# Segment softmax over the running maximum with decaying sums, in a two-layer graph network

## The chip, the cores and the metric

One core of a Trainium2 chip runs the whole program. Its engines are TensorE (PE), VectorE (DVE), ScalarE (ACT), GpSimd (POOL) and SyncE (SP, which issues DMAs). The metric is the program's time on the device in microseconds (us), the median of some runs.

## What is computed

A node table x (100000 x 64), 25000 edges sorted by destination, and edge attributes. The first layer sends messages along the edges and combines them for each destination by a softmax over the edges that end there, per feature:

```python
h = jnp.maximum(_layernorm(x, axis=-1), 0.0)
msg = jax.nn.relu(h[src] + edge_attr @ W_edge) + EPS_MSG
max_per = jax.ops.segment_max(msg, dst, num_segments=N)
exp_s = jnp.exp(msg - max_per[dst])
sum_per = jax.ops.segment_sum(exp_s, dst, num_segments=N)
alpha = exp_s / (sum_per[dst] + EPS_SOFTMAX)
agg = jax.ops.segment_sum(msg * alpha, dst, num_segments=N)
out = agg + h
```

Then come `out @ W1`, a batch norm over all nodes, relu, `@ W2` and a residual. The second layer takes the mean of the neighbours, concatenates, multiplies and adds again.

## The kernel before, in words

The 25000 edges lie in 2 halves of 98 x 128 columns: partitions 0 to 63 hold the 64 features of one half, 64 to 127 those of the other. They are cut into EC = 14 chunks of W = 896 columns. `reg_a` holds the messages of all chunks, `reg_m` the running maximum. `same` is a byte per column: 1 where an edge has the destination of the edge before it.

The stages follow each other: node pass 1 (49 chunks; layer norm, Gram matrix of all nodes in PSUM), sources (14 chunks; messages, and the running maximum by a scan over `same` and the product in PSUM, L1239), softmax (14 chunks), destinations (14 chunks, corrections to the Gram matrix), statistics, node pass 2 (49 chunks), and the edge pass (28 chunks) in which the rows with edges are made and scattered over the output.

The softmax stage is VectorE's program from L1263 on. First 14 scans run backward over `reg_m` (L1269), chunk 13 first, so that each edge has the maximum of its whole segment. Then, per chunk, software-pipelined over three steps: subtraction (L1278), on ScalarE the exponential into PSUM (`exponent`, L995), on VectorE the sum scan (L1285), the weighting (L1288) and the weighted sum scan (L1293), on ScalarE logarithm and exponential of its negative (`logarithm` L1002, `inverse` L1008), on VectorE a Newton step (L1309, L1312) and the product (L1321), on TensorE seven transposes (`turn_agg`, L779), and on ScalarE 14 copies of 64 columns scaled by a flag that keeps only segment ends (`end_rows`, L1015). At the half's border the last column is linked by a product with `swap` (L762, L768, L770) and two one-column operations (L1299).

What sets the order around it: each engine works through its own program, and semaphores are waited for by counts. GpSimd gathers x_src, then x_dst (L412, 196 indirect DMAs each), waits for `agg_rows` chunk by chunk to put the aggregates into `agg_tab` (L438), gathers them by source (L412), and then patches the output (L455), for which it waits for the edge pass. SyncE's program after the source stage is: load two destination chunks (L593), 50 stores of zeros into `agg_tab` (L574), the bias broadcast (L599), wait for `agg_made` of all chunks, then the loads and stores of the destination stage:

```python
with e.Fori(0, ZEROS) as i:
    zero(i)
e.dma_start(bias_sb[:, :].rearrange("p (t d) -> p t d", d=D),
            b_out.rearrange("(a t d) -> a t d", a=1, t=1).to_broadcast([P, 8, D])).then_inc(bias_in, 16)
e.wait_ge(agg_made, EC)
```

## Time and profile before

| | |
|---|---|
| median of 3 runs | 1404.74 us (1399.15 to 1405.38) |
| profiled execution, its own time | 1394.16 us |
| its span, first to last instruction | 1392.4 us |
| mean granted clock of TensorE | 0.873 |
| VectorE busy | 1144.0 us (82%) |
| GpSimd busy | 992.3 us (71%) |
| TensorE busy | 981.5 us (70%) |
| ScalarE busy | 858.9 us (62%) |
| DMA | 277.57 MB, 199 GB/s in the mean |

Busy shares are means over stages with different limits; what counts is which wait ends last in a stage. A timeline row gives start, duration, engine, line, operation, output and inputs with their shape, and in brackets the idle time before it and what ended it. "SPq" rows are DMA issues of SyncE. A granted clock of 1.00 is 2.4 GHz, 0.50 is 1.2 GHz.

### The profile page before, as it was taken

To read this page: it belongs to the slowest core of one execution; us is meant where nothing else is said; L and a number is where in the kernel's file an instruction comes from. 1 tells how busy PE (TensorE), PEld (TensorE's weight loads), DVE (VectorE), ACT (ScalarE), POOL (GpSimd) and SP (SyncE) were. 2 spreads that over 40 slices of the span, in tenths; PEclk is the share of its full clock that TensorE was granted. 3 is DMA by queue.
4 is the path that set the end of the run, shared out by engine and by line. 5 is a ranking of instruction groups with operands and counts; after the bars stand their busy time and mean duration, and the time that the engine had idled before them with its cause. 6 is when DMAs were issued, how large, how long until landed. Compare 5 with 4: busy or idle time off the path is not lost. (4 is left out here: it accounts for less than half of the span.)

```text
span 1392.4 us, 23066 instructions
## 1 busy us (share of the span) xinstructions
PE 981.5 (70%) x6779; PEld 797.5 (57%) x6779; DVE 1144.0 (82%) x1292; ACT 858.9 (62%) x2161; POOL 992.3 (71%) x1052
## 2 busy tenths in 40 slices
PE   1766766677111223558999999999997888988871
PEld 1655656555001112446777777777775667777761
DVE  4999999688999997966888888888885688888870
ACT  2888888455068887745666666666664455555530
POOL 4777777677876777777777767777776077777775
PEclk9999999899555555668999999999998899999985
DMA  5888888997894114673656666677665455545420
GB/s 131 263 288 285 279 283 271 284 237 217 339 408 151 52 52 134 197 236 99 204 197 207 205 200 225 218 234 243 229 232 187 133 154 168 170 149 177 153 65 16
DMA packets 148047, 277.57 MB, mean 199 GB/s; under 512 B 51448, under 2 KB 81502, under 8 KB 147870
## 3 DMA queue, kind: packets, MB, share of 16 engines
q1 hardware_dynamic: 113278, 227.11, 48.3%
q0 software_dynamic: 34720, 49.90, 13.1%
q8 instruction: 20, 0.33, 0.1%
q14 instruction: 29, 0.24, 0.0%
HBM read 156.48 MB, written 121.97 MB: 200 GB/s over the span
## 5 line engine op out<-in xcount | busy, mean ns | idle before, releaser
L852 PEld LDWEIGHTS psum<-w_sb,yb 128*128 128x128 f32 x2352 | 279.5, 195 | 78.5 <-issue 70.2
L852 PE MATMUL psum<-w_sb,yb 128*128 128x64 f32 x2352 | 292.1, 278 | 18.7 <-DVE x1b L1467 15.6
L455 POOL DMA_INDIRECT out_dram<-reg_m,put_idx x196 | 195.3, 997 | 107.9 <-issue 94.3
L1067 ACT ACTIVATE yb<-psum,vecs 128x1024 f32<-128x1024 f32 (+1 forms) x154 | 179.2, 1164 | 117.2 <-PE psum L809 112.9
L412 POOL DMA_INDIRECT gb<-in_x_dram,dst_idx x196 | 200.4, 1022 | 69.2 <-issue 61.6
L438 POOL DMA_INDIRECT agg_tab<-reg_m,put_idx x196 | 196.7, 1003 | 62.4 <-issue 62.4
L412 POOL DMA_INDIRECT gb<-in_x_dram,src_idx x196 | 185.5, 946 | 74.0 <-issue 59.4
L412 POOL DMA_INDIRECT gb<-agg_tab,src_idx x196 | 185.7, 948 | 64.0 <-issue 59.4
L712 PE MATMUL psum<-hb 128*128 128x129 f32 x784 | 105.1, 289 | 81.4 <-DVE hb L1207 81.4
L881 PE MATMUL psum<-wa_blk,h1t 128*128 128x128 f32 x980 | 151.2, 286 | 0.2 <-ACT h1t L1074 0.2
L712 PEld LDWEIGHTS psum<-hb 128*128 128x128 f32 x784 | 95.8, 199 | 92.5 <-DVE hb L1207 80.4
L881 PEld LDWEIGHTS psum<-wa_blk,h1t 128*128 128x128 f32 x980 | 127.3, 195 | 36.5 <-ACT h1t L1074 36.5
L779 PE MATMUL psum<-ident,yb 128*128 128x128 f32 x98 | 24.5, 428 | 143.7 <-DVE yb L1321 143.7
L942 ACT ACTIVATE sq<-xc 128x64 f32<-128x64 f32 x392 | 94.3, 242 | 35.7 <-DVE xc L1174 34.9
L1481 DVE TENSOR_REDUCE st<-sq 128x16 f32<-128x1024 f32 (+1 forms) x77 | 89.7, 1165 | 29.3 <-ACT sq L1086 29.3
L809 PE MATMUL psum<-reg_a,w_dup 64*128 64x512 f32 x392 | 111.8, 647 | 1.4 <-ACT yb L1067 1.4
L779 PEld LDWEIGHTS psum<-ident,yb 128*128 128x128 f32 x98 | 19.0, 223 | 148.6 <-DVE yb L1321 106.1
L1492 DVE SCALAR_TENSOR_TENSOR hb<-xc,psum 128x1024 f32<-128x1024 f32 (+1 forms) x77 | 90.3, 1173 | 7.4
L1467 DVE TENSOR_TENSOR reg_a<-psum,reg_a 128x512 f32<-128x512 f32 x98 | 67.2, 686 | 29.1 <-PE psum L852 29.1
L944 ACT ACTIVATE sq<-xc 128x512 f32<-128x512 f32 (+1 forms) x77 | 56.7, 736 | 51.6 <-DVE xc L1174 51.6
L1086 ACT ACTIVATE sq<-xc 128x1024 f32<-128x1024 f32 (+1 forms) x77 | 78.2, 1015 | 14.5 <-DVE xc L1475 10.8
L1207 DVE SCALAR_TENSOR_TENSOR hb<-xc,psum 128x1024 f32<-128x1024 f32 (+1 forms) x63 | 74.9, 1189 | 7.8 <-DVE psum L1186 3.1
(187 smaller groups left out, 2167.4 us busy)
## 6 DMA issues: line engine op xcount, KB each, us to landing
reg_a<-in_x_dram SPq DMA_DIRECT2D x98, 512.0 KB, 5.9
ht_node<-reg_m SPq DMA_DIRECT2D x49, 512.0 KB, 3.5
reg_a<-ht_node SPq DMA_DIRECT2D x49, 512.0 KB
agg_tab<-zeros SPq DMA_DIRECT2D x50, 500.0 KB, 8.9
out_dram<-reg_a SPq DMA_DIRECT2D x48, 512.0 KB, 3.0
xb<-x_src SPq DMA_DIRECT2D x28, 448.0 KB, 5.0
xb<-x_dst SPq DMA_DIRECT2D x28, 448.0 KB, 3.5
x_src<-gb POOLq DMA_DIRECT2D x14, 448.0 KB, 5.8
```

Of the source, the lines that this page charges most:

```text
L412: e.indirect_dma_start(gb[c % 2][:, t * D:(t + 1) * D], None, table, bass.IndirectOffsetOnAxis(ap=idx[:, tile_cols(c, t)], axis=0),).then_ ...
L438: e.indirect_dma_start(agg_tab, bass.IndirectOffsetOnAxis(ap=put_idx[:, tile_cols(c, t)], axis=0), reg_m[:, c * W + t * D:c * W + (t + 1) ...
L455: e.indirect_dma_start(out, bass.IndirectOffsetOnAxis(ap=put_idx[:, tile_cols(c, t)], axis=0), dest_x1[c % 4][:, t * D:(t + 1) * D], None, ...
L712: e.matmul(ps_g[:, 0:P + 1], hb[ch.s][:, j, 0:P], hb[ch.s][:, j, :], start=(first and j == 0), stop=False, skip_group_check=True)
L809: mm = e.matmul(ps_z[:, a, 0:n * P], w1_dup[a * D:(a + 1) * D, :], h[a * D:(a + 1) * D, :], start=True, stop=True)
L852: mm = e.matmul(w_bank(ch, u)[:, (2 * j + a) * D:(2 * j + a + 1) * D], yb[u][:, (a * 4 + j) * P:(a * 4 + j + 1) * P], w2_sb[:, :], start=T ...
L881: mm = e.matmul(o, h1t[u][:, j * P:(j + 1) * P], wa_blk[:, :], start=False, stop=(j == n - 1), skip_group_check=True)
L942: e.activation(sq[:, t * D:(t + 1) * D], xc[ch.s][:, t * D:(t + 1) * D], ACT.Square, accum_out=st[ch.s][:, 1, t:t + 1])
L1067: e.activation(yb[u][:, :].rearrange("p (a q) -> p a q", a=2)[:, :, 0:n * P], ps_z[:, :, 0:n * P], ACT.Relu, bias=shift_c, scale=scale_c). ...
L1086: e.activation(sq[:, 0:n], xc[ch.s][:, 0:n], ACT.Square).then_inc(l_squared, 1)
L1481: e.tensor_reduce(st[ch.s][:, 1, 0:ch.tiles], tile_rows(sq, ch), AX.X, ALU.add).then_inc(l_ssq, 1)
L1492: e.scalar_tensor_tensor(out=hb[ch.s][:, 0:ch.pairs, 0:P], in0=pair_rows(xc[ch.s], ch), scalar=0.0, in1=across(ch, ps_rstd2), op0=ALU.max, ...
```

## The change

The backward scans go. The softmax runs over the running maximum itself: the exponential is taken of message minus running maximum, and wherever the maximum grows, the sums so far are multiplied by a decay, exp(old maximum - new maximum), which takes the place of the 0-or-1 flag `same` in both sum scans. At the begin of a segment the decay has to be 0: its argument gets -1e30 there. TensorE forms this argument in PSUM, per chunk in two pieces (512 and 384 columns): minus identity times `reg_m`, plus a bf16 product with two rows of -1e30 or 0 (`begin`), plus identity times `reg_m` one column earlier. ScalarE takes its exponential into `decay`. The rows of `begin` go through a table in DRAM (`begin_tab`), as the flags do, and come back in pieces of 2 x 896 per chunk, in four buffers: chunks 0 to 3 ahead of the first source load, chunks 4 to 13 behind the bias load in SyncE's program, each behind the decay product that frees its buffer. The sums move from `reg_m` to `e_sum`, the PSUM banks change, and the Gram matrix of node pass 1 is copied out of its bank ahead of the softmax and added back behind the destination stage. ScalarE's tables are loaded by hand: one set with square root at the start and behind the softmax, one with both exponential and logarithm for the softmax. VectorE keeps the subtraction, now one chunk ahead and before the product of the chunk before.

The diff, cut to its core:

```diff
+        begin = [b[:, :].bitcast(BF16) for b in (*ht, *h1t)]
+        e_sum = [hin[n][:, 0:W] for n in range(2)]
+        decay = [x1b[n][:, 0:W] for n in range(2)]
...
+        ps_arg, ps_exp, ps_inv = (psum[:, n:n + 2, :].rearrange("p a b -> p (a b)")[:, 0:W] for n in (2, 4, 6))
+        ps_link = ps_arg[:, 0:2]
+        ps_link_max = psum[:, 7, 511:512]
+        arg_pieces = ((0, 4 * P), (4 * P, W))
...
+            diagonal(minus[:, :], 0, fill=-1.0)
...
+            for base, step in ((D - 1, -1), (0, 1)):
+                e.wait_ge(const_made, made)
+                note(e.affine_select(out=half_sel[:, :], in_=half_sel[:, :], compare_op=ALU.is_ge, fill=0.0,
+                                     base=base, pattern=[[step, P]], channel_multiplier=-step * D))
...
             def keep_flags():
...
+                e.wait_ge(flags_made, 5)
+                for a in range(2):
+                    e.dma_start(begin_tab[a, 1:HALF + 1].rearrange("(t p) -> t p", p=P), begins[0:HT, a, :])\
+                        .then_inc(begin_put, 16)
...
+            def load_begins(c):
+                first = 1 if c == 0 else 0
+                e.dma_start(begin[c % 4][0:2, first:W], begin_tab[:, c * W + first:(c + 1) * W])\
+                    .then_inc(begin_in[c % 4], 16)
...
                 if at(-1) and at(0) is None:
+                    e.wait_ge(begin_put, 32)
+                    for c in range(4):
+                        load_begins(c)
                     for c in range(2):
                         load_source_x(Chunk(SOURCES, 2, 0, c))
                         load_attrs(Chunk(SOURCES, 2, 0, c))
...
                         b_out.rearrange("(a t d) -> a t d", a=1, t=1).to_broadcast([P, 8, D])).then_inc(bias_in, 16)
+            for c in range(4, EC):
+                e.wait_ge(decay_arg, c - 3)
+                load_begins(c)
             e.wait_ge(agg_made, EC)
...
             e.wait_ge(run_made, EC)
...
+            e.wait_ge(gram_kept, 2)
+            e.matmul(ps_link_max, swap[:, :], reg_m[:, BORDER], start=True, stop=True).then_inc(link_ps, 1)
+
+            def max_ready(c):
+                if c == 0:
+                    e.wait_ge(msg_made, EC - 1)
+                if c == EC - 1:
+                    e.wait_ge(msg_made, EC)
+                    e.wait_ge(max_linked, 2)
+
+            def decay_args(c):
+
+                max_ready(c)
+                wait_past(e, decay_made, c)
+                e.wait_ge(begin_in[c % 4], (c // 4 + 1) * 16)
+                for a, b in arg_pieces:
+                    skip = 1 if c == 0 and a == 0 else 0
+                    m = c * W + a
+                    e.matmul(ps_arg[:, a:b], minus[:, :], reg_m[:, m:c * W + b],
+                             start=True, stop=False, skip_group_check=True)
+                    e.matmul(ps_arg[:, a:b], half_sel[0:2, :], begin[c % 4][0:2, a:b],
+                             start=False, stop=False, skip_group_check=True)
+                    mm = e.matmul(ps_arg[:, a + skip:b], ident[:, :], reg_m[:, m + skip - 1:c * W + b - 1],
+                                  start=False, stop=True, skip_group_check=True)
+                mm.then_inc(decay_arg, 1)
+
+            def turn_agg(c):
+                e.wait_ge(agg_made, c + 1)
+                wait_past(e, agg_rows, c)
+                for j in range(EJ):
+                    mm = e.transpose(ps_agg[:, j * P:(j + 1) * P], agg_t[c % 2][:, j * P:(j + 1) * P],
+                                     ident[:, :])
+                mm.then_inc(agg_turned, 1)
 
             def bring_sums():
 
...
+                e.wait_ge(decay_made, EC)
                 e.wait_ge(e_summed, EC)
...
+                e.matmul(ps_link[:, 0:1], swap[:, :], e_sum[(EC - 1) % 2][:, W - 1:W], start=True, stop=True)\
+                    .then_inc(link_ps, 1)
                 e.wait_ge(a_summed, EC)
                 e.matmul(ps_link[:, 1:2], swap[:, :], reg_a[:, BORDER], start=True, stop=True).then_inc(link_ps, 1)
 
...
+            decay_args(0)
+            for c in range(EC + 2):
+                if c + 1 < EC:
+                    decay_args(c + 1)
+                if c >= 2:
+                    turn_agg(c - 2)
+                if c == EC - 1:
                     bring_sums()
...
-            run(e, EDGES, turn_agg, lead=2)
...
+            e.preload_act_table_set("sqrt_and_others")
             e.wait_ge(const_made, CONSTS)
...
+            def exponent(c):
+                e.wait_ge(exp_arg, c + 1)
+                wait_past(e, a_summed, c)
+                e.activation(ps_exp, e_sum[c % 2], ACT.Exp).then_inc(exp_made, 1)
+
+            def decays(c):
+                e.wait_ge(decay_arg, c + 1)
+                wait_past(e, a_summed, c - 1)
+                e.activation(decay[c % 2], ps_arg, ACT.Exp).then_inc(decay_made, 1)
+
+            def logarithm(c):
+
+                e.wait_ge(e_summed, c + 1)
+                if c == EC - 1:
                     e.wait_ge(sums_linked, 2)
...
+                e.activation(xc[c % 2][:, 0:W], e_sum[c % 2], ACT.Ln, bias=soft_eps).then_inc(inv_guess, 1)
+
+            def inverse(c):
+
+                wait_past(e, agg_made, c)
+                e.wait_ge(inv_guess, c * 2 + 1)
+                e.activation(ps_inv, xc[c % 2][:, 0:W], ACT.Exp, scale=-1.0).then_inc(inv_guess, 1)
+
+            def end_rows(c):
+
+                e.wait_ge(agg_turned, c + 1)
                 for t in range(ET):
...
+                    at = c * ET + t
                     act = e.activation(reg_m[:, at * D:(at + 1) * D], ps_agg[:, t * D:(t + 1) * D], ACT.Copy,
                                        scale=seg_end[:, at:at + 1])
                 act.then_inc(agg_rows, 1)
 
...
+            e.preload_act_table_set("natural_log_exp_and_others")
             e.wait_ge(msg_made, EC)
-            run_flat(EDGES, soften, lag=2)
+            decays(0)
+            for c in range(EC + 2):
+                if c < EC:
+                    exponent(c)
+                if 1 <= c <= EC:
+                    logarithm(c - 1)
+                if c + 1 < EC:
+                    decays(c + 1)
+                if 1 <= c <= EC:
+                    inverse(c - 1)
+                if c >= 2:
+                    end_rows(c - 2)
+
+            e.preload_act_table_set("sqrt_and_others")
...
+            e.tensor_scalar(begins[0:HT, :, :], goes_on[0:HT, :, :], -1.0, FAR_BELOW, ALU.add, ALU.mult)\
+                .then_inc(flags_made, 1)
+            e.memset(begin[0][:, 0:1], 0.0).then_inc(flags_made, 1)
...
+            e.tensor_copy(gram_sb[:, :], ps_g[:, 0:P]).then_inc(gram_kept, 1)
+            e.tensor_copy(sum_c, ps_g[:, P:P + 1]).then_inc(gram_kept, 1)
             e.wait_ge(link_ps, 1)
             e.wait_ge(border_set, 2)
...
+            e.tensor_tensor(edge_max, ps_link_max, link_both, ALU.mult).then_inc(max_linked, 1)
             e.wait_ge(run_made, EC)
             e.wait_ge(max_linked, 1)
-            for c in reversed(range(EC)):
-                m = reg_m[:, c * W:(c + 1) * W][:, ::-1]
-                wait_past(e, max_made, EC - 1 - c)
-                e.tensor_tensor_scan(m, same[:, c * W + 1:(c + 1) * W + 1][:, ::-1], m,
-                                     edge_max if c == EC - 1 else reg_m[:, (c + 1) * W:(c + 1) * W + 1],
-                                     ALU.mult, ALU.max).then_inc(max_made, 1)
-            e.wait_ge(max_made, EC)
...
+            e.tensor_tensor(reg_m[:, BORDER], reg_m[:, BORDER], edge_max, ALU.max).then_inc(max_linked, 1)
+
+
+            def running_sums(c):
+                a = reg_a[:, c * W:(c + 1) * W]
+                e.wait_ge(decay_made, c + 1)
+                e.wait_ge(exp_made, c + 1)
+                if c:
+                    e.wait_ge(e_summed, c)
+                if c >= 2:
+                    e.wait_ge(newton_a, c - 1)
+                e.tensor_tensor_scan(e_sum[c % 2], decay[c % 2], ps_exp, e_sum[1 - c % 2][:, W - 1:W] if c else 0.0,
+                                     ALU.mult, ALU.add).then_inc(e_summed, 1)
+                e.wait_ge(e_summed, c + 1)
                 e.scalar_tensor_tensor(out=ps_exp, in0=a, scalar=MSG_EPS, in1=ps_exp, op0=ALU.add, op1=ALU.mult)\
                     .then_inc(weighted, 1)
...
+                e.wait_ge(weighted, c + 1)
+                if c:
+                    e.wait_ge(a_summed, c)
+                e.tensor_tensor_scan(a, decay[c % 2], ps_exp, reg_a[:, c * W - 1:c * W] if c else 0.0,
+                                     ALU.mult, ALU.add).then_inc(a_summed, 1)
+
+            def argument(c):
+                e.wait_ge(msg_made, c + 1)
+                if c >= 2:
+                    e.wait_ge(newton_b, c - 1)
+                if c == EC - 1:
+                    e.wait_ge(max_linked, 2)
+                e.tensor_tensor(e_sum[c % 2], reg_a[:, c * W:(c + 1) * W], reg_m[:, c * W:(c + 1) * W], ALU.subtract)\
+                    .then_inc(exp_arg, 1)
+
+            def link_sums():
+                e.wait_ge(a_summed, EC)
+                e.wait_ge(link_ps, 3)
+                for n, column in enumerate((e_sum[(EC - 1) % 2][:, W - 1:W], reg_a[:, BORDER])):
+                    e.scalar_tensor_tensor(out=column, in0=ps_link[:, n:n + 1], scalar=link_up, in1=column,
+                                           op0=ALU.mult, op1=ALU.add).then_inc(sums_linked, 1)
+
+            def newton(c):
+
+                g, total = ps_inv, e_sum[c % 2]
+                e.wait_ge(inv_guess, c * 2 + 2)
+                e.wait_ge(e_summed, min(c + 2, EC))
+                e.scalar_tensor_tensor(out=total, in0=total, scalar=SOFTMAX_EPS, in1=g, op0=ALU.add, op1=ALU.mult)\
                     .then_inc(newton_a, 1)
...
+                e.wait_ge(newton_a, c + 1)
+                e.scalar_tensor_tensor(out=g, in0=total, scalar=-2.0, in1=g, op0=ALU.add, op1=ALU.mult)\
                     .then_inc(newton_b, 1)
 
...
+            def aggregated(c):
+                wait_past(e, agg_turned, c - 1)
+                e.wait_ge(newton_b, c + 1)
+                e.wait_ge(a_summed, min(c + 2, EC))
+                if c == EC - 1:
                     e.wait_ge(sums_linked, 2)
...
-            run(e, EDGES, soften, lag=2)
+                e.scalar_tensor_tensor(out=agg_t[c % 2][:, 0:W], in0=ps_inv, scalar=-1.0,
+                                       in1=reg_a[:, c * W:(c + 1) * W], op0=ALU.mult, op1=ALU.mult)\
+                    .then_inc(agg_made, 1)
+
+            argument(0)
+            for c in range(EC + 1):
+                if c < EC:
+                    running_sums(c)
+                if c >= 1:
+                    newton(c - 1)
+                if c + 1 < EC:
+                    argument(c + 1)
+                if c >= 1:
+                    aggregated(c - 1)
+                if c == EC - 1:
+                    link_sums()
...
-            e.tensor_tensor(gram_sb[:, :], ps_g[:, 0:P], blocks[:, :], ALU.mult).then_inc(stat, 1)
-            e.tensor_copy(sum_c, ps_g[:, P:P + 1]).then_inc(stat, 1)
+            e.tensor_tensor(gram_sb[:, :], ps_g[:, 0:P], gram_sb[:, :], ALU.add).then_inc(gram_kept, 1)
+            e.wait_ge(gram_kept, 3)
+            e.tensor_tensor(gram_sb[:, :], gram_sb[:, :], blocks[:, :], ALU.mult).then_inc(stat, 1)
+            e.tensor_tensor(sum_c, ps_g[:, P:P + 1], sum_c, ALU.add).then_inc(stat, 1)
```

## Rows read from the trace of the kernel before

**Rows 1.** Table of stages: microseconds, busy time of each engine, granted clock, DMA share.

```profile
core 0: us, PE busy (x) PEld busy (x) DVE busy (x) ACT busy (x) POOL busy (x), PEclk, DMA share, GB/s
386.00:531.00 145.00, 25.67 (x102) 19.99 (x102) 131.12 (x102) 118.97 (x267) 105.69 (x114) 0.50 0.42 155
630.00:1075.00 445.00, 434.39 (x3144) 343.89 (x3144) 371.22 (x442) 287.54 (x394) 332.37 (x353) 0.98 0.63 207
```

**Rows 2.** GpSimd's timeline: its first scatter into the output.

```profile
1114.35 1.01 POOL L455 DMA_INDIRECT out_dram<-reg_m,put_idx  x1 [36.31 <-issue]
```

**Rows 3.** VectorE's timeline from the last running maximum to the first sum scan.

```profile
353.11 2.08 DVE L1239 TENSOR_TENSOR_SCAN reg_m<-same,reg_m,psum 128x896 f32<-128x896 uint8 x1 [1.92 <-PE psum L749]
...
356.14 2.08 DVE L1269 TENSOR_TENSOR_SCAN reg_m<-same,links,reg_m 128x896 f32<-128x896 uint8 x1
358.26 27.52 DVE L1269 TENSOR_TENSOR_SCAN reg_m<-same,reg_m 128x896 f32<-128x896 uint8 x13
...
389.23 2.02 DVE L1285 TENSOR_TENSOR_SCAN reg_m<-same,psum 128x896 f32<-128x896 uint8 x1 [1.27 <-ACT psum L995]
```

**Rows 4.** VectorE's timeline: sum scans of chunks 1, 2 and 4.

```profile
396.76 2.08 DVE L1285 TENSOR_TENSOR_SCAN reg_m<-same,reg_m,psum 128x896 f32<-128x896 uint8 x1 [1.34 <-ACT psum L995]
...
405.24 1.08 DVE L1278 TENSOR_TENSOR reg_m<-reg_a,reg_m 128x896 f32<-128x896 f32 x1
406.23 2.07 DVE L1285 TENSOR_TENSOR_SCAN reg_m<-same,reg_m,psum 128x896 f32<-128x896 uint8 x1
...
425.49 2.08 DVE L1285 TENSOR_TENSOR_SCAN reg_m<-same,reg_m,psum 128x896 f32 x1
```

**Rows 5.** ScalarE's timeline: exponential of chunk 0.

```profile
388.28 0.92 ACT L995 ACTIVATE psum<-reg_m 128x896 f32<-128x896 f32 x1
```

**Rows 6.** The end of the stage: last sum scan (VectorE), last end rows (ScalarE).

```profile
511.71 2.07 DVE L1285 TENSOR_TENSOR_SCAN reg_m<-same,reg_m,psum 128x896 f32<-128x896 uint8 x1
...
528.17 2.97 ACT L1015 ACTIVATE reg_m<-psum,seg_end 128x64 f32<-128x64 f32 x14 [1.91 <-PE psum L779]
```

**Rows 7.** TensorE's timeline at five places: two bursts from idle, fp32 products, transposes.

```profile
31.77 3.78 PE L712 MATMUL psum<-hb 128*128 128x129 f32 x16 [11.67 <-DVE hb L1207]
...
37.05 2.30 PE L712 MATMUL psum<-hb 128*128 128x129 f32 x16
...
287.22 1.67 PE L744 MATMUL psum<-yb,we_blk 128*128 128x512 f32 x4
...
521.50 1.75 PE L779 MATMUL psum<-ident,yb 128*128 128x128 f32 x7 [3.83 <-DVE yb L1321]
...
625.41 3.39 PE L841 MATMUL psum<-bias_sb,ident 128*128 128x512 f32 x4 [1.86 <-DVE vecs L1421]
```

**Rows 8.** SyncE's issues, the bias load's time to landing, GpSimd's store beside them.

```profile
354.26 65.21 SPq L574 DMA_DIRECT2D agg_tab<-zeros  x50
419.68 1.12 SPq L599 DMA_DIRECT2D bias_sb<-in_L_gnn_b_dram  x1
...
DMA to landing us min/median/max: 22.6/22.6/22.6
...
426.58 0.58 POOL L419 DMA_DIRECT2D x_dst<-gb  x1
...
443.62 0.94 POOL L412 DMA_INDIRECT gb<-in_x_dram,dst_idx  x1 [7.62 <-DMA x_dst<-gb]
```

**Rows 9.** Table of stages, columns as in rows 1: where the zeros' traffic ends.

```profile
426.00:428.00 2.00, 0.46 (x3) 0.06 (x1) 1.97 (x2) 1.50 (x8) 1.70 (x3) 0.50 0.88 326
428.00:430.00 2.00, 0.00 (x0) 0.00 (x0) 1.88 (x2) 1.98 (x9) 1.39 (x3) 0.50 0.13 43
```

**Rows 10.** Instructions by line, 386 to 531 us, then 356 to 386: busy, mean ns.

```profile
L995 ACT ACT_TABLE_LOAD x14 | 18.0, 1283 | 35.5 <-DVE reg_m L1278 30.8 <-DVE reg_a L1293 4.4
L412 POOL DMA_INDIRECT gb<-in_x_dram,dst_idx x106 | 103.0, 971 | 39.6 <-issue 32.0 <-DMA x_dst<-gb 7.6
...
L412 POOL DMA_INDIRECT gb<-in_x_dram,dst_idx x15 | 26.5, 1769 | 4.6 <-issue 4.6
```

111 lines of the change are left out of this document (14 added, 97 removed).

## The prediction

> **What bounds the kernel now.** I read the table of stages first, then GpSimd's timeline at its long wait, then each engine's timeline in the softmax stage. In the table [rows 1] the second node pass (630 to 1075 us) is TensorE's, 434.4 us busy of 445; the softmax stage (386 to 531 us) is VectorE's, 131.1 of 145, at a granted clock of 0.50 on TensorE, 1.2 GHz, the lower of its two levels. GpSimd issues indirect DMAs all through, so it could be the real bound. It isn't: behind its third gather, at 1078, it stands for 36.3 us before the first of its scatters into the output, with which the program ends [rows 2]. That wait ends on the computing engines. So the chain that counts runs over messages, softmax, destinations, node pass, edge pass, and a microsecond moved in the softmax moves the end, as long as GpSimd's 36 us aren't used up from the other side.
>
> Inside the stage, in order of time: the last running maximum starts at 353.11, then come 14 backward scans (one at 356.14, 13 in 27.52 us), two subtractions, and the first sum scan at 389.23 [rows 3]. From there a chunk takes VectorE 9.5 to 9.7 us, sum scan to sum scan (396.76 to 406.23 is 9.47): two scans of 2.08, five operations of about 1.1, hardly a gap [rows 4]. ScalarE is busy 118.97/14 = 8.5 us a chunk [rows 1], two table loads of 1.28 in it [rows 10], and waits for VectorE.
>
> **What the change removes.** The 14 backward scans: 29.6 us on the path [rows 3]. The two table loads a chunk: beside VectorE, so worth nothing there [rows 1, 4]. ScalarE gets one more exponential a chunk (0.92 [rows 5]) for 2.56 of loads: 8.5 - 2.6 + 0.9 = 6.8 us of work in a period of 9.5. The Trainium skill (ScalarE: Activation LUTs, What ACT_TABLE_LOAD costs) gives 2.66 us for a switch with its drain. By it ScalarE would need some 11 us a chunk and be the bound, and the change would take over 1 us off each; the rows show 1.28 us [rows 10] and a ScalarE that has time left, so the sum doesn't use it.
>
> **The steady period.** VectorE keeps the same seven operations; the decays come in as fp32 where the flags were bytes. Scans with a byte operand in SBUF or all in SBUF take the same 2.07 to 2.08 [rows 3, 4], so I keep 2.08. The new order puts the subtraction of the next chunk ahead of the aggregate. Behind it stands a chain: subtraction 1.08, exponential 0.92, then the sum scan, 2.08 in all with the 0.03 that lies between engines (exponential ends 389.20, scan starts 389.23 [rows 3, 5]), against 2.0 to 2.05 for subtraction and aggregate now. In all 9.47 + 0.03 = 9.50 a chunk [rows 4], against (511.71 - 425.49)/9 = 9.58 now [rows 4, 6]. Bounds: 9.4 and 9.9.
>
> TensorE gets, per chunk, 2 x 896 columns of fp32 in two passes, 3584 columns, and 896 of bf16. Price: 4 passes with 2 x 512 and 2 x 384 columns take 1.67 us at the higher level (0.93 ns a column), four of 512 take 3.39 at the lower (1.66 ns) [rows 7]. That is 3.3 or 5.9 us, and 0.4 to 1.5 for the bf16 part, which no row shows (from half an fp32 pass at the high level to a whole one at the low): 3.7 to 7.4. With 1.75 for the seven transposes [rows 7] at most 9.2 a chunk, under 9.5. The first burst after idleness costs 3.78 us where the next like it costs 2.30 [rows 7]; so I take 5.4 for a burst from idle.
>
> **Where the change adds a wait, and what is queued there.** The decay's argument for chunk c needs a two-row piece of `begin_tab`. Chunks 0 to 3 are loaded before the source stage. Chunks 4 to 13 are loaded by SyncE, behind the zeroing of `agg_tab` and the bias load in its program. The profile shows what that means: 50 zero stores are issued from 354.26 over 65.21 us, the bias at 419.68 [rows 8]. The DMA engines are full until about 427.5 (share 0.88 in 426 to 428, 0.13 behind) [rows 9]. The bias takes 22.6 us to land, until 442.3, though the DMA engines are then mostly idle (share 0.13), and a 448 KB store that GpSimd issued at 426.58 comes in at 443.6 only [rows 8, 9].
>
> When would chunk 4 want its piece? Last running maximum ends 355.2; two copies of the Gram matrix and sum, link product, two one-column operations: 356.7; decay product, behind the link product at 356.2, until 361.6; two exponentials, so first sum scan at 363.5 (now 389.23). The second comes 5.25 + 2.07 = 7.3 later, the fifth (chunk 4) at 363.5 + 7.3 + 3 x 9.5 = 399.3. With decay product and exponential ahead, its piece is wanted from about 391. It can't even be issued before 420.8.
>
> What is queued behind this wait: on TensorE the transposes of chunk 1; on ScalarE the wait for decays(4) holds inverse(2) and end_rows(1); on VectorE newton(2) waits for inverse(2), so all three stand from about 395 on.
>
> **When it ends.** Bounds for the landing: 430 (the zeros drained, and two microseconds to land) and 443.6 (the store that GpSimd issued in the same crowd). I take 442.5, with the bias, since the piece stands behind it in the same queue and the store of [rows 8] shows that what is issued in that crowd isn't in before it. The Trainium skill (DMA: Bandwidth & Descriptors, How many engines (k)) says that a copy from SyncE runs on the lowest-numbered k engines, k dividing both slowest dimensions. By it the bias, if k = 1, and the two-row piece, k = 2, share engine 0 and its ring: 442.5 again, not 430.
>
> From 442.5: decay product 5.4 (447.9), decays(4) 0.95 (448.85), inverse(2) 0.95 (449.8), newton 2.2 (452.0), subtraction 1.1, exponential 0.95: sum scan of chunk 4 at 454.1, now 425.49 [rows 4]: +28.6. Nine periods at -0.08: -0.7. Tail: from the last sum scan (511.71) to the last end row (528.17 + 2.97) it is 19.4 us [rows 6]. The link of the sums moves behind Newton and aggregate of chunk 12, some 2.5 later, and the two table loads behind it (2.56) go: 0. Small edits outside, my estimates: four more DMA issues ahead of the first source load, each less than the 1.12 of the bias [rows 8], I take 0.35 (+1.4), a float operation more at the start (+0.4), two table loads less there, one of 1.28 on the path (-1.3); one add more on the Gram matrix (+0.3). Sum: 28.6 - 0.7 + 0.8 = +28.7, rounded 28.5.
>
> What is late next: the destination stage starts 28 us later. GpSimd then is well ahead (its puts run from 556 to 815 whoever comes). Its gathers even gain: during the backward scans one takes 1.77 us against 0.97 [rows 10], 15 of them, some 12 us; and that only lengthens its wait in [rows 2]. So nothing gives the time back.
>
> Profiled execution: 1394.16 (span 1392.4), 10.6 under the median of the runs, 1404.74, which it should keep. 1394.2 + 28.5 = 1422.7; on the median 1433.
>
> **Rivals.** (a) The piece isn't held by the bias: it lands at 430, all is 12.5 us less, +16, 1421. For it: the DMA engines are nearly idle from 428; against: the late store. Chance 0.17. (b) On top of the wait TensorE becomes the bound: if the bf16 piece cost a whole fp32 product at the lower level (3.0), 5.9 + 3.0 + 1.75 = 10.65, 1.15 more on each of nine chunks, +39, 1443. Against: it has one pass in place of two, and the clock rises under load [rows 7]. 0.05. (c) The other side: the pieces are in when wanted, so the backward scans' time is won. First scan 363.5, last 484.8 (363.5 + 7.3 + 12 x 9.5): 511.7 - 484.8 = 26.9 gained, less 0.8: 1378.6. It holds if the piece of chunk 4 lands before 391; break-even is 28.5 before 442.5, a landing at 414. It needs SyncE to get past the zeros 30 us earlier than [rows 8] shows. 0.05. (d) The stall is there and is absorbed, by a slack that I don't see, or the landing falls at 411 to 417: no change, 1405. Against: [rows 2]. 0.04.
>
> **How the numbers follow.** Forecast (wait until the bias lands): 0.69, its own range 1427 to 1441 (TensorE's burst 3.7 to 7.4, period 9.4 to 9.9, +-3 us of scatter). To leave no more than 2 in 10 out I take in (a): 1416 to 1442. Measurable is about 0.5% (7 us): slower 0.91, same 0.04, faster 0.05.
>
> **What would show it.** The timeline of VectorE: first sum scan near 363, no backward scans; four chunks, then a gap of 40 to 50 us in all three engines, ended by a DMA `begin_tab`; next sum scan near 454; then periods of 9.5. SyncE's load of `begin_tab` for chunk 4 issued near 421. No table load between exponential and logarithm. GpSimd's wait before its scatters into the output grows by some 40 us. I am wrong if the stage's sum scans run through without the gap, if the gap ends near 430, or if the end moves by less than the stage.

## The result and the profile after

The changed kernel takes 1434.05 us (median of 3 runs, 1432.77 to 1439.5) against 1404.74: a ratio of 1.0231, 95% interval 1.0173 to 1.0288 (estimated from all the runs, so a little off the quotient of the two medians, 1.0209). Six more runs, beside eleven of the kernel before, gave 1440.97 against 1406.53, 1.0225 (1.0171 to 1.0278). The change costs some 2.3%.

The page of the changed kernel, its span and the busy time of each engine:

```profile
span 1432.3 us, 23301 instructions
PE 1067.4 (75%) x6919; PEld 825.3 (58%) x6919; DVE 1117.5 (78%) x1284; ACT 829.6 (58%) x2146; POOL 986.2 (69%) x1057
```

VectorE has 26.5 us less to do than before (1117.5 against 1144.0) and ScalarE 29.3 less, and the time is longer. TensorE has 85.9 us more to do, so either its new work costs or something waits. VectorE's timeline of the changed kernel shows a wait; these rows answer to [rows 3] and [rows 4]:

```profile
345.49 2.08 DVE L1310 TENSOR_TENSOR_SCAN reg_m<-same,reg_m,psum 128x896 f32<-128x896 uint8 x1 [1.92 <-PE psum L778]
...
357.42 2.02 DVE L1350 TENSOR_TENSOR_SCAN hin<-x1b,psum 128x896 f32<-128x896 f32 x1 [7.44 <-ACT psum L1054]
...
384.07 2.08 DVE L1350 TENSOR_TENSOR_SCAN hin<-x1b,hin,psum 128x896 f32<-128x896 f32 x1
...
443.42 1.09 DVE L1382 SCALAR_TENSOR_TENSOR hin<-hin,psum 128x896 f32<-128x896 f32 x1 [54.02 <-ACT psum L1072]
...
447.88 2.08 DVE L1350 TENSOR_TENSOR_SCAN hin<-x1b,hin,psum 128x896 f32<-128x896 f32 x1
...
554.25 1.09 DVE L1240 TENSOR_REDUCE psum<-xb 128x14 f32<-128x896 f32 x1 [4.83 <-ACT reg_m L1079]
```

The backward scans are gone: the first sum scan starts 11.9 us behind the start of the last running maximum, where it was 36.1. Chunks 0 to 3 are summed by 389.4. Then VectorE stands for 54 us. The brackets, followed from engine to engine, say what it waits for. ScalarE, TensorE and SyncE's issues in the changed kernel, from their timelines, and the time to landing of the bias load:

```profile
441.66 0.92 ACT L1059 ACTIVATE x1b<-psum 128x896 f32<-128x896 f32 x1 [56.71 <-PE psum L813]
...
435.20 2.04 PE L809 MATMUL psum<-reg_m,minus 128*128 128x512 f32 x2 [59.52 <-DMA ht<-begin_tab]
437.18 0.60 PE L811 MATMUL psum<-ht,half_sel 2*128 2x512 bf16 x1
...
440.70 0.91 PE L813 MATMUL psum<-reg_m,ident 128*128 128x384 f32 x2
...
409.59 1.21 SPq L625 DMA_DIRECT2D bias_sb<-in_L_gnn_b_dram  x1
410.85 9.00 SPq L543 DMA_DIRECT2D ht<-begin_tab  x1
...
DMA to landing us min/median/max: 25.3/25.3/25.3
```

VectorE waits for the inverse, ScalarE for the decay's argument, TensorE for a 3.5 KB piece of `begin_tab` (chunk 4). SyncE began to issue it right behind the bias, at 410.85, and the issue itself took 9.00 us. The bias landed at 409.59 + 25.3 = 434.89; TensorE starts 0.3 later. In the repeat the bias landed at 446.36 and TensorE started at 446.68. The table of stages shows what the DMA engines did meanwhile:

```profile
420.00:422.00 2.00, 0.00 (x0) 0.00 (x0) 0.00 (x0) 0.00 (x0) 1.39 (x3) 0.50 1.04 420
422.00:424.00 2.00, 0.00 (x0) 0.00 (x0) 0.00 (x0) 0.00 (x0) 1.47 (x2) 0.50 0.35 121
424.00:426.00 2.00, 0.00 (x0) 0.00 (x0) 0.00 (x0) 0.00 (x0) 1.62 (x2) 0.50 0.10 28
```

They are full with the zeros until 422. From 424 to 434 their mean busy share is only 0.10 to 0.27, while the three engines still wait.

From the start of the last running maximum to the destinations' first row sum it is 208.76 us, before 178.06: +30.7. The two profiled executions differ by 39.9 (1434.05 against 1394.16): 7.6 less ahead of this stretch, 30.7 more in it, 16.8 more behind it. What the outer two are comes at the end of the experiments.

### The profile page after: what moved, and what is told of

Read it like the earlier page. It is cut to its first block and busy times, and to the rows that moved or that the text cites. A ratio compares the mean times of both kernels' runs of the same rounds, so it can differ in the third digit from the quotient of the medians.

```text
span 1432.3 us, 23301 instructions
## 1 busy us (share of the span) xinstructions
PE 1067.4 (75%) x6919; PEld 825.3 (58%) x6919; DVE 1117.5 (78%) x1284; ACT 829.6 (58%) x2146; POOL 986.2 (69%) x1057
## 5 line engine op out<-in xcount | busy, mean ns | idle before, releaser
L910 PEld LDWEIGHTS psum<-w_sb,yb 128*128 128x128 f32 x2352 | 286.8, 199 | 79.7 <-issue 71.3
L910 PE MATMUL psum<-w_sb,yb 128*128 128x64 f32 x2352 | 299.6, 282 | 16.1 <-DVE x1b L1543 15.4
L453 POOL DMA_INDIRECT agg_tab<-reg_m,put_idx x196 | 197.9, 1010 | 65.8 <-issue 65.8
L427 POOL DMA_INDIRECT gb<-in_x_dram,dst_idx x196 | 191.7, 978 | 61.9 <-issue 61.9
L741 PE MATMUL psum<-hb 128*128 128x129 f32 x784 | 102.0, 283 | 81.4 <-DVE hb L1278 81.4
L741 PEld LDWEIGHTS psum<-hb 128*128 128x128 f32 x784 | 92.7, 193 | 93.1 <-DVE hb L1278 82.2
L1557 DVE TENSOR_REDUCE st<-sq 128x16 f32<-128x1024 f32 (+1 forms) x77 | 89.7, 1165 | 29.5 <-ACT sq L1154 29.5
L1568 DVE SCALAR_TENSOR_TENSOR hb<-xc,psum 128x1024 f32<-128x1024 f32 (+1 forms) x77 | 90.4, 1173 | 7.4
L809 PE MATMUL psum<-reg_m,minus 128*128 128x512 f32 (+1 forms) x56 | 35.1, 716 | 66.3 <-DMA ht<-begin_tab 59.5
L1148 ACT ACTIVATE psum<-bias_sb 128x512 f32<-128x512 f32 x126 | 69.7, 580 | 21.3 <-DVE reg_m L1576 17.8
L1142 ACT ACTIVATE h1t<-psum 128x512 f32<-128x512 f32 x126 | 67.6, 583 | 21.7 <-PE psum L923 18.4
```

The lines of the kernel that those rows point to most:

```text
L427: e.indirect_dma_start(gb[c % 2][:, t * D:(t + 1) * D], None, table, bass.IndirectOffsetOnAxis(ap=idx[:, tile_cols(c, t)], axis=0),).then_ ...
L453: e.indirect_dma_start(agg_tab, bass.IndirectOffsetOnAxis(ap=put_idx[:, tile_cols(c, t)], axis=0), reg_m[:, c * W + t * D:c * W + (t + 1) ...
L741: e.matmul(ps_g[:, 0:P + 1], hb[ch.s][:, j, 0:P], hb[ch.s][:, j, :], start=(first and j == 0), stop=False, skip_group_check=True)
L910: mm = e.matmul(w_bank(ch, u)[:, (2 * j + a) * D:(2 * j + a + 1) * D], yb[u][:, (a * 4 + j) * P:(a * 4 + j + 1) * P], w2_sb[:, :], start=T ...
L1557: e.tensor_reduce(st[ch.s][:, 1, 0:ch.tiles], tile_rows(sq, ch), AX.X, ALU.add).then_inc(l_ssq, 1)
L1568: e.scalar_tensor_tensor(out=hb[ch.s][:, 0:ch.pairs, 0:P], in0=pair_rows(xc[ch.s], ch), scalar=0.0, in1=across(ch, ps_rstd2), op0=ALU.max, ...
```

## The experiments

"The stage" below is that stretch, from VectorE's timeline of each run: last running maximum to the destinations' first row sum.

| run | time, us | ratio (95%) | stage, us |
|---|---|---|---|
| before | 1404.74 | 1 | 178.1 |
| before again (control) | 1411.07, one run | | 177.9 |
| after | 1434.05 | 1.0231 (1.0173 to 1.0288) | 208.8 |
| after again | 1440.97 | 1.0225 (1.0171 to 1.0278) | 211.2 |
| bias behind the pieces | 1420.64 | 1.0102 (1.0079 to 1.0126) | 197.9 |
| bias in eight parts | 1439.5, one run | | 209.3 |
| zeros behind the pieces | 1383.75 | 0.983 (0.981 to 0.9851) | 154.5 |
| pieces and zeros interleaved | 1380.52 | 0.9817 (0.9791 to 0.9844) | 151.6 |
| interleaved, again | 1385.9 | 0.9859 (0.9814 to 0.9904) | 154.6 |
| spaced | 1378.99 | 0.9808 (0.9769 to 0.9848) | 147.7 |
| spaced, again | 1377.26 | 0.9799 (0.9757 to 0.9841) | 147.6 |
| before without backward scans | 1374.63 | 0.978 (0.9732 to 0.9828) | 148.3 |
| before with placed table loads | 1404.08 | 0.998 (0.9952 to 1.0008) | 175.3 |

### Where the wait comes from: the order of SyncE's program

Theory: the piece of chunk 4 waits for what SyncE issues ahead of it, first the fifty zero stores, then the bias. Rivals: it waits for the DMA engines whatever its place, or TensorE's new work is what costs. The control, and three orders of the same DMAs in the changed kernel.

> The kernel before, unchanged, once more with a profile, to see how much of the 39.9 us between the two profiled executions is scatter outside the softmax stage. Theory (the loss is made in the softmax stage alone, 30.7 us from the start of the last running maximum to the first row sum of the destinations): that stretch takes 178 us again within 1 us, the source and node stages before it and the node and edge passes behind it vary by up to 10 us, and the whole time is 1395 to 1406. Rival (something outside the stage got slower by the change): every stretch outside repeats within 2 us and the time is 1394 to 1396.

Interleaved, each piece ahead of five zero stores, the bias last:

```diff
-            with e.Fori(0, ZEROS) as i:
-                zero(i)
-            e.dma_start(bias_sb[...], b_out...).then_inc(bias_in, 16)
             for c in range(4, EC):
                 e.wait_ge(decay_arg, c - 3)
                 load_begins(c)
+                for i in range((c - 4) * 5, (c - 3) * 5):
+                    zero(i)
+            e.dma_start(bias_sb[...], b_out...).then_inc(bias_in, 16)
```

> The changed kernel, with the ten loads of begin pieces taken out from behind the zeroing: each is issued first, then five of the 50 zero stores, and the bias load comes last. Theory (all three engines stood for the piece of chunk 4, queued behind zeros and bias): no gap of 54 us; the stretch from the last running maximum to the destinations falls from 208.8 to 11.9 + 7.3 + 12 x 9.67 + 19.3 = 154.5 us, 54 less; against the kernel before 23.5 less: about 1380 us, ratio 0.983. Rival (the decaying sums as such are slow, the chain of TensorE, ScalarE and VectorE is what costs): the stretch stays above 178 and the time above 1405.

Measured 0.9817: all of the wait is gone, 1.8% faster than before, though the same bytes go through the same queue. The sum scans run through from 361.80 to 485.28. The mere order of SyncE's issues is worth 57 us of the stage (208.8 against 151.6, and 211.2 against 154.6 in the repeats).

The bias moved behind the ten loads, the zeros left in front:

```diff
-            e.dma_start(bias_sb[...], b_out...).then_inc(bias_in, 16)
             for c in range(4, EC):
                 e.wait_ge(decay_arg, c - 3)
                 load_begins(c)
+            e.dma_start(bias_sb[...], b_out...).then_inc(bias_in, 16)
```

> The changed kernel, with the bias load moved from ahead of the ten loads of begin pieces to behind them; the zeros stay ahead. Theory (the piece lands behind the bias, because they share a ring): the wait ends when the zeros are drained (422.3 in the changed kernel's trace) and 1.5 us later, not at 435.2: 11.5 us less, about 1422 us, ratio 1.013. Rival (the zeros alone hold it, or a landing behind so full a queue takes 13 us whatever is in it): the wait still ends 13 us after the zeros are drained, time 1432 to 1436.

TensorE's and SyncE's timelines of this kernel:

```profile
425.23 2.05 PE L809 MATMUL psum<-reg_m,minus 128*128 128x512 f32 x2 [47.82 <-DMA ht<-begin_tab]
...
347.82 64.08 SPq L600 DMA_DIRECT2D agg_tab<-zeros  x50
412.11 0.94 SPq L543 DMA_DIRECT2D ht<-begin_tab  x1
```

TensorE goes on at 425.23, 13.1 us behind the piece's issue and as the last zeros drain (DMA share 0.89 in 422 to 424, 0.31 in 424 to 426); in the changed kernel 24.4 us behind it. The issue of the piece took 0.94 us here, in the changed kernel 9.00. The stage is 10.9 us shorter. So the wait has two parts: about 11 us are the bias, the rest the zeros.

Bias and loads in front, all fifty zero stores behind them:

> The changed kernel, with the 50 zero stores moved behind bias and loads of begin pieces, so that the bias stands ahead alone. Theory (bias alone lands 17 us after its issue, long before the piece of chunk 4 is wanted): no gap, the same 54 us less as with the interleaved stores, 1380 us; zeros then run from about 440 to 505 us and hold up the loads of the destination stage by up to 5 us. Rival (two-row loads are slow in themselves, some 20 us each): a gap of some us before every chunk from 4 on, 1400 us or more.

0.983, stage 154.5: with nothing but the bias ahead there is no wait for a piece (the bias is issued at 354.78, long before the piece of chunk 4 is wanted). The zeros are what makes both matter.

### Why the bias holds the piece

```diff
-            e.dma_start(bias_sb[:, :].rearrange("p (t d) -> p t d", d=D),
-                        b_out.rearrange("(a t d) -> a t d", a=1, t=1).to_broadcast([P, 8, D])).then_inc(bias_in, 16)
+            for t in range(8):
+                e.dma_start(bias_sb[:, t * D:(t + 1) * D],
+                            b_out.rearrange("(a d) -> a d", a=1).to_broadcast([P, D])).then_inc(bias_in, 16)
```

> The changed kernel with the bias loaded by eight DMAs of 64 columns each in place of one of 8 x 64. In the changed kernel the pieces behind the bias land 11 us later than without it, at a DMA share of about one engine in sixteen. If it is the form of that one DMA that puts all of it on one engine, and the parts are spread over all of them, the bias lands within 2 us of the drained zeros and the stage takes 198 us, as with the bias moved away. If the parts run on one engine too (same bytes, same 1024 pieces of 256 bytes), the stage takes 208.8 as in the changed kernel, and the DMA share behind the zeros is 0.06 to 0.1 for 11 us.

The stage took 209.3: the second theory, the parts behave as the whole did. SyncE's and TensorE's timelines, and the table of stages, of this kernel:

```profile
416.93 10.46 SPq L626 DMA_DIRECT2D bias_sb<-in_L_gnn_b_dram  x8
427.44 0.62 SPq L543 DMA_DIRECT2D ht<-begin_tab  x2
...
441.77 2.05 PE L810 MATMUL psum<-reg_m,minus 128*128 128x512 f32 x2 [59.88 <-DMA ht<-begin_tab]
...
426.00:428.00 2.00, 0.00 (x0) 0.00 (x0) 0.00 (x0) 0.00 (x0) 1.44 (x2) 0.50 1.03 405
428.00:430.00 2.00, 0.00 (x0) 0.00 (x0) 0.00 (x0) 0.00 (x0) 1.65 (x2) 0.50 0.31 111
```

Here the piece was issued about 1 us ahead of the drained zeros, and still came 13 us behind them. (The DMA share there, 0.13 in 430 to 432, is over the expected 0.06 to 0.1, as GpSimd's gathers run beside it.) What the bias does shows best where it runs nearly alone, in the kernel with the bias behind (issued at 474.0, landed after 15.0 us); its table of stages:

```profile
480.00:482.00 2.00, 2.00 (x4) 0.46 (x3) 1.96 (x2) 2.00 (x12) 1.70 (x2) 0.50 0.07 19
```

The share of 0.07 is a mean over the sixteen engines; that of a single one at work would be 0.06, and so it is tempting to say that the bias uses one. The trace has the start and duration of every DMA packet, and they say otherwise. The bias is 1024 packets of 256 B, each 15 to 18 ns long. Here they start within 13.6 us, one every 13.3 ns on average. But with the zeros behind, 155 of them start between 358 and 359 us, up to 11 in flight at once, and in the changed kernel up to 8 at once between 422 and 423, as the zeros let go. One engine with one packet at a time fits 55 to 67 in a microsecond. So more than one engine carries the bias, each mostly idle, and its pace comes from something else, which no run here finds.

What the packets do show is the order. In the changed kernel the last of the bias's packets starts at 434.35, and the first of a piece (two of 1792 B each) at 434.30, though SyncE was done with issuing it at 419.85. In the repeat it is 445.79 and 445.63, with the bias in eight parts 441.18 and 440.77, and with the zeros behind, where the piece was issued at 364.33, 370.27 and 371.30. The DMA packet counts of the changed kernel, from 430 to 434.3 us and from 434.3 to 435, have the pieces as those between 512 B and 2 KB, none and then eight (four pieces):

```profile
DMA packets 483, 0.24 MB, mean 56 GB/s; under 512 B 407, under 2 KB 407, under 8 KB 483
DMA packets 147, 0.15 MB, mean 207 GB/s; under 512 B 76, under 2 KB 84, under 8 KB 147
```

To within about 1 us the pieces move when the bias's 1024 small packets are through, in all four of these executions. The Trainium skill (DMA: Bandwidth & Descriptors, How many engines (k)) gives 16 engines for a tile of 128 partitions, and for a copy on k engines the lowest-numbered k. By it the bias runs on all sixteen, which the packets in flight agree with, and shares the rings of the lowest two with the two-row piece. Which engine a packet ran on no trace here shows, so that the shared ring is what holds the piece is argued, not shown; a hold-up ahead of the rings, where SyncE's DMAs are turned into packets, would look the same.

### What the change could win: the backward scans

```diff
-            for c in reversed(range(EC)):
-                m = reg_m[:, c * W:(c + 1) * W][:, ::-1]
-                ...
-            e.wait_ge(max_made, EC)
```

> The kernel before, with the fourteen backward scans of the running maximum left out and nothing else (the output then rests on maxima that aren't those of the whole run; the work of all that follows is unchanged). It prices what the change set out to remove. If these scans lie on the path that sets the end: -29.6 us (13 scans in 27.52 us and one of 2.08), about 1375, ratio 0.979. If something else had hidden them (GpSimd's gathers, the zeroing), the time stays at 1405.

Stage 148.3, 29.7 less than the 178 of before, and 1374.6, 32.3 under the 1407.0 of before beside it. The scans lie on the path to the end with their full length. The interleaved version gets 23 to 26 of these 29.7 us. Most of what is missing stands ahead of the first sum scan, where the first decay needs TensorE's burst: it starts 8.9 us behind the start of the last running maximum (11.9 in the repeat), here 6.4.

### The table loads

```diff
+            e.preload_act_table_set("sqrt_and_others")
...
+            e.preload_act_table_set("natural_log_exp_and_others")
...
+            e.preload_act_table_set("sqrt_and_others")
```

> The kernel before with the hand-placed table loads of the change alone; the softmax stage's arithmetic and order stay. By the trace ScalarE has slack in the steady stage, so what is left is one load of 1.28 us at the start, two in the tail of the stage (2.6 us) and next to nothing for each chunk: -4 us, about 1401, ratio 0.997. Rival: the loads pace the stage (two per chunk, each with more than the 1.28 us that a row shows): at 2.66 us a switch, 28 of them, ScalarE would be the bound and the gain -20 us or more, ratio 0.985.

0.998: the rival is excluded (its 2.66 us is the figure of the Trainium skill, ScalarE: Activation LUTs, What ACT_TABLE_LOAD costs; the load's row here is 1.28 us [rows 10]). The stage is 2.7 us shorter. VectorE's timeline of this kernel shows where:

```profile
387.48 2.02 DVE L1288 TENSOR_TENSOR_SCAN reg_m<-same,psum 128x896 f32<-128x896 uint8 x1
...
393.74 2.08 DVE L1288 TENSOR_TENSOR_SCAN reg_m<-same,reg_m,psum 128x896 f32<-128x896 uint8 x1
```

The waits of 1.27 and 1.34 us that stand ahead of the first two sum scans in [rows 3] and [rows 4] are gone, and nothing else: from chunk 2 on the period is 9.59 as before, and the tail behind the last sum scan is 19.46 in both (528.15 - 508.69 against 531.17 - 511.71). I had expected 2.6 there. The total of -2.9 us isn't told from nothing (the interval takes in 1); the 2.7 in the stage is.

### The period of the steady state

The changed kernel's chunks follow each other every 9.67 us, not every 9.50. That isn't slower than before. VectorE's timeline of the kernel before, Newton's second step and what follows it, and the last sum scan but one ([rows 6] has the last):

```profile
451.31 1.10 DVE L1312 SCALAR_TENSOR_TENSOR psum<-reg_m,psum 128x896 f32<-128x896 f32 x1
452.50 1.09 DVE L1321 SCALAR_TENSOR_TENSOR yb<-psum,reg_a 128x896 f32<-128x896 f32 x1
...
454.51 2.07 DVE L1285 TENSOR_TENSOR_SCAN reg_m<-same,reg_m,psum 128x896 f32 x1
...
503.10 2.07 DVE L1285 TENSOR_TENSOR_SCAN reg_m<-same,reg_m,psum 128x896 f32 x1
```

From chunk 4 to chunk 12 the period before is (503.10 - 425.49)/8 = 9.70 us, and only the last is 8.61, as VectorE has no subtraction left to do in it. In the changed kernel the last is as long as the others, since the subtraction of the last chunk stands right ahead of its scan:

```profile
534.93 2.08 DVE L1350 TENSOR_TENSOR_SCAN hin<-x1b,hin,psum 128x896 f32<-128x896 f32 x1
```

Over the nine periods it is 87.05 us against 86.22. Could the period be shorter? VectorE's timeline of the interleaved version, one period:

```profile
446.54 2.08 DVE L1350 TENSOR_TENSOR_SCAN hin<-x1b,hin,psum 128x896 f32<-128x896 f32 x1
448.66 1.10 DVE L1353 SCALAR_TENSOR_TENSOR psum<-reg_a,psum 128x896 f32<-128x896 f32 x1
449.79 2.08 DVE L1358 TENSOR_TENSOR_SCAN reg_a<-x1b,reg_a,psum 128x896 f32<-128x896 f32 x1
451.78 1.06 DVE L1382 SCALAR_TENSOR_TENSOR hin<-hin,psum 128x896 f32<-128x896 f32 x1
452.88 1.09 DVE L1385 SCALAR_TENSOR_TENSOR psum<-hin,psum 128x896 f32<-128x896 f32 x1
454.08 1.09 DVE L1367 TENSOR_TENSOR hin<-reg_a,reg_m 128x896 f32<-128x896 f32 x1
455.09 1.08 DVE L1394 SCALAR_TENSOR_TENSOR yb<-psum,reg_a 128x896 f32<-128x896 f32 x1
456.21 2.08 DVE L1350 TENSOR_TENSOR_SCAN hin<-x1b,hin,psum 128x896 f32<-128x896 f32 x1
```

Read the distances of the starts, not the durations. An operation whose successor doesn't need it takes 1.01 (454.08 to 455.09) or 1.99; one whose successor waits for it takes 2.12, 1.13, 1.10 or 1.20. The subtraction L1367 overwrites what the second Newton step has just read, so it waits for its direct neighbour: 0.19 us, in every chunk. The kernel before paid the same there, with the aggregate in its place (451.31 to 452.50). The next scan needs the exponential of that subtraction, so it can't start before 454.08 + 2.13 = 456.21, though the aggregate ahead of it would let it at 1.01. The spaced version gives the subtraction a buffer of its own and puts an independent operation between most pairs (first the two orders of the operations, in words; then the line of the subtraction):

```diff
-    e_sum(c)  weight(c)  a_sum(c)  newton1(c-1)  newton2(c-1)  argument(c+1)  aggregated(c-1)
+    e_sum(c)  argument(c+1)  weight(c)  newton1(c-1)  a_sum(c)  newton2(c-1)  aggregated(c-1)
...
-                e.tensor_tensor(e_sum[c % 2], reg_a[:, c * W:(c + 1) * W], reg_m[:, c * W:(c + 1) * W], ALU.subtract)\
+                e.tensor_tensor(sq[:, 0:W], reg_a[:, c * W:(c + 1) * W], reg_m[:, c * W:(c + 1) * W], ALU.subtract)\
```

> The interleaved version (each piece of begin_tab ahead of five zero stores), and in it the subtraction writes a buffer of its own, and VectorE's seven operations are ordered so that only one of them (the aggregate, behind Newton's second step) waits for its direct neighbour. My reading of the 9.67 us period is: seven operations that cost 2.0 or 1.01 us each when the next is independent (9.02 in all), plus 0.10 to 0.19 us for each of the waits on a direct neighbour and 0.13 for the exponential's chain. Then the period becomes 9.17 and the time falls by 13 x 0.5 = 6.5 us against the interleaved version, to about 1374, ratio 0.977. Rival: the period is set by the busy times of VectorE or by TensorE (burst and transposes, some 8.6 us), and stays at 9.6: 1380, ratio 0.982.

VectorE's timeline of the spaced version:

```profile
446.04 2.07 DVE L1349 TENSOR_TENSOR_SCAN hin<-x1b,hin,psum 128x896 f32<-128x896 f32 x1
448.03 1.06 DVE L1369 TENSOR_TENSOR sq<-reg_a,reg_m 128x896 f32<-128x896 f32 x1
449.01 1.09 DVE L1354 SCALAR_TENSOR_TENSOR psum<-reg_a,psum 128x896 f32<-128x896 f32 x1
450.01 1.08 DVE L1382 SCALAR_TENSOR_TENSOR hin<-hin,psum 128x896 f32<-128x896 f32 x1
451.01 2.07 DVE L1361 TENSOR_TENSOR_SCAN reg_a<-x1b,reg_a,psum 128x896 f32<-128x896 f32 x1
453.00 1.07 DVE L1387 SCALAR_TENSOR_TENSOR psum<-hin,psum 128x896 f32<-128x896 f32 x1
454.16 1.09 DVE L1396 SCALAR_TENSOR_TENSOR yb<-psum,reg_a 128x896 f32<-128x896 f32 x1
455.17 2.07 DVE L1349 TENSOR_TENSOR_SCAN hin<-x1b,hin,psum 128x896 f32<-128x896 f32 x1
```

The period is 9.13 us with the same seven operations; the expected 9.17 holds. But the median, 1378.99, lay only 1.5 under that of the interleaved version, which had been run on another chip, and whose profiled execution had its first sum scan 8.9 us behind the last maximum, with TensorE's burst at a granted clock of 1.00, where the spaced one's came after 12.0. So both again, side by side on one chip.

> The interleaved version once more, in the same session as the spaced one, since their difference is smaller than what two sessions tell apart. Both theories: 0.982 of before (1380).

> The spaced version once more. Its profile showed the period at 9.13 us (expected 9.17) in place of 9.67, and the stage from the first sum scan to the destinations' first row sum 7.1 us shorter than in the interleaved one; but its median was only 1.5 us lower. Theory one: those 7 us reach the end, and the two medians of different sessions hid it behind the scatter of the later stages, which follows TensorE's granted clock: 6 to 7 us less than the interleaved version here. Theory two: the later stages take it back, as they are paced by something that the stage's end doesn't move: 0 to 2 us less.

1377.26 against 1385.9, 8.6 less. Over both pairs (12 runs and 10, on two chips) the medians are 1378.3 and 1383.3: 5.0 less, where 6.5 was expected. That the gain reaches the end is likely, its size isn't settled to better than some us. The spaced version is the fastest found that computes the whole, 0.980 of before.

> The changed kernel once more, beside the others. Time: 1.023 of before. In its profile the stretch from the last running maximum to the destinations' first row sum should be 208.8 us again (the wait for the piece of chunk 4 is set by queues that always hold the same work), while what lies behind varies by up to 18 us with the granted clock of TensorE (861 us of it in one execution of the kernel before at 0.98 to 1.00 over the last 200 us, 879 in another at 0.91).

### What varies outside the stage

After again: stage 211.2, not the 208.8 expected. The piece was in 91.2 us behind the start of the last maximum, where it had been 89.7, and TensorE's burst took 7.3 us in place of 6.4. And it was 876.0 us from the destinations' first row sum to the end. That stretch took 861.2 in the profiled execution of before, 879.4 in its control, 878.1 in that of after. So the 16.8 us behind the stage, in the pair of the result, lie within what one kernel varies by from one execution to the next, and nothing shows them to be the change. The table of stages, first of before, then of its control, over 200 us near the end:

```profile
1131.17:1231.17 100.00, 89.14 (x663) 70.94 (x662) 84.05 (x100) 53.65 (x82) 72.95 (x74) 1.00 0.52 166
1231.17:1331.17 100.00, 89.74 (x665) 72.50 (x663) 82.52 (x98) 54.33 (x81) 71.60 (x73) 0.98 0.51 159
```

```profile
1129.95:1229.95 100.00, 91.88 (x633) 72.83 (x632) 78.91 (x93) 51.28 (x78) 69.65 (x71) 0.91 0.48 155
1229.95:1329.95 100.00, 91.00 (x627) 72.60 (x625) 79.26 (x94) 51.57 (x78) 68.14 (x69) 0.91 0.48 150
```

At a granted clock of 0.91 TensorE does 5% fewer matmuls (1260 against 1328) in the same 200 us, in the same kernel. Likewise ahead of the stage: the last running maximum starts anywhere from 345.5 to 355.5 in the six executions of after and of the versions made from it by order alone.

## Why the prediction came out

The forecast was 1433 with a range of 1416 to 1442, slower; 1434.05 came. Its mechanism, a wait for the piece behind zeros and bias, is what the trace and the orders of issue show, but not every term has its size. That the median came within about 1 us is partly luck: the stage lost 2.8 us more than forecast, and in the repeat the two medians are 34.4 apart, not 29.3.

- **The wait and its end.** The piece came in with the bias, taken at 442.5, that is 89.4 us behind the start of the last running maximum; it was 89.7. Issued at 410.85, where I wrote "near 421": 10 us earlier, 7.6 of them because the whole stage ran earlier. Rival (a), an end with the drained zeros, is what happens without the bias in front (425.23), so it was a real case, and the sentence against it, the late store of [rows 8], pointed the right way. The sentence with k = 1 for the bias isn't needed for 442.5: by the packets the bias ran on more than one engine, and the pieces came behind it all the same.
- **TensorE's burst.** I took 5.4 us; behind the wait it took 6.4 (435.20 to 441.6), at 0.50 of the clock until its last third. 1.0 too little. The first scan, forecast 10.4 behind the last maximum (363.5), came 11.9 behind it for the same reason: that didn't move the end, as the wait took it up.
- **The period.** Forecast 9.50, a gain of 0.08 a chunk over 9.58; measured 9.67. This step failed, and not by the change: its base, 9.47, was read between the sum scans of chunks 1 and 2, and 9.58 is a mean whose last period is the short one of 8.61. From chunk 4 on the kernel before took 9.70. What the change did add, the chain of subtraction and exponential ahead of the scan, took 2.13 (454.08 to 456.21) where 2.08 was forecast and the aggregate and subtraction of before took 2.01 (452.50 to 454.51). 9 x 0.17 = 1.5 us.
- **The tail.** Forecast unchanged, 19.3 against 19.46.
- **The sum.** For the stage 28.6 - 0.7 = 27.9 was forecast and 30.7 came: 0.3 of it the landing, 1.0 the burst, 1.5 the period.
- **The small edits outside** (+0.8) can't be seen: what lies ahead of the stage varies by 10 us with nothing changed in it. They stay unshown.
- **The profiled execution.** 1422.7 was forecast by its own sum, and it was 1434.05, 11.4 more. I let the execution of before keep its 10.6 us under the median; its low time went with a better clock in the later stages, and was no property of the kernel. The forecast of the median was nearer for going by medians.
- **Nothing gives the time back.** GpSimd's first scatter into the output, against [rows 2], of the changed kernel:

```profile
1146.95 1.02 POOL L470 DMA_INDIRECT out_dram<-reg_m,put_idx  x1 [78.30 <-issue]
```

Its wait grew from 36.3 to 78.3, by 42; "some 40" was forecast.

- **The rivals.** (b) TensorE as the bound: not so, the bf16 piece takes 0.33 to 0.60 us, not 3.0, and in the spaced version TensorE keeps up with a period of 9.13. (c) A gain of 26.1 us if the pieces are in when wanted, 1378.6: that is what the interleaved version shows, 1380.52 and 1385.9. (d) Absorption: none.

## What to carry to other kernels

A small load that a pipeline needs is as late as what stands in front of it in its queue, and packets count there as bytes do (256 KB in 1024 packets held it some 11 us): when a change adds a load to an existing issuing engine, list what that engine issues ahead of it and put bulk stores behind or between the small loads. Then look at the distances between starts on the bounding engine, and give neighbours that depend on each other something independent between them. And when two profiled executions are compared, compare the stages that the change touches; the rest moves with the granted clock.

## What the runs showed of the hardware that was not expected

- A broadcast load of 256 KB (64 floats to 128 partitions, eight times) moves as 1024 packets of 256 B, one every 13.3 ns nearly alone (19 to 21 GB/s, DMA share 0.07 to 0.08). It took 15.0 us to land so, and 22.6 to 26.2 behind the zeros. With up to 11 of its packets in flight at once it wasn't held to one engine.
- A VectorE operation of 896 columns costs 1.01 us where the next one is independent and 1.10 to 1.20 where it waits for it, scans 1.99 and 2.12: spacing them took 0.54 us off a period of 9.67.
- GpSimd's indirect gathers took 1.77 us each during the backward scans [rows 10], and 1.01 from 348 to 378 us in the kernel before without them, the zeros flowing in both. So it is the scans; that it is because they read and write SBUF alone, where most of VectorE's other operations read PSUM, wasn't tested. In the changed kernel, from 348 to 378 us:

```profile
L427 POOL DMA_INDIRECT gb<-in_x_dram,dst_idx x24 | 23.3, 971 | 7.3 <-issue 7.3
```

- The same decay burst of chunk 0 took 4.2 us at a granted clock of 1.00 (interleaved version) and 7.1 in its repeat, at 0.50 until its last piece: this alone is 3 us of the stage, 151.6 against 154.6. Both came behind the same idle time of 2.5 us. TensorE's timeline, first products of the burst, of the first and then of the second:

```profile
355.64 1.11 PE L809 MATMUL psum<-reg_m,minus 128*128 128x512 f32 x2
```

```profile
357.12 2.05 PE L809 MATMUL psum<-reg_m,minus 128*128 128x512 f32 x2
```
